# Masked copies of queries one batch earlier in ScalarE's order, in the first attention of a two-layer transformer kernel

## The chip, the core and the metric

The kernel runs on one core of a Trainium2 chip. The metric is the device time of one execution, in microseconds (us), smaller is better. The core has five engines that run beside each other, each working through its own list of instructions in the order written: TensorE (PE in the profile; PEld is its weight load) multiplies matrices into PSUM, VectorE (DVE) and ScalarE (ACT) read PSUM and the on-chip memory, GpSimd (POOL) reads the on-chip memory only, and SyncE (SP) issues most of the transfers. Engines meet only at semaphores: an instruction waits until a count has been reached.

## The reference, cut to what matters

Two layers, each an attention and a feed-forward part, run over x of 8 batches x 128 tokens x 256 features. The change lies in the first attention, whose keys and values come from a second input, the context:

```python
# layer 0, attention: 16 heads of 16 features, 8 batches, 128 queries, 128 keys
q = (x @ wq.T).reshape(B, L, NH, HD)
k = (memory_tokens @ wk.T).reshape(B, M, NH, HD)
v = (memory_tokens @ wv.T).reshape(B, M, NH, HD)
attn = jnp.einsum('blhd,bmhd->bhlm', q, k) * scale
attn = jnp.where(memory_mask[:, None, None, :], attn, -jnp.inf)
attn = jax.nn.softmax(attn, axis=-1)
out = jnp.einsum('bhlm,bmhd->blhd', attn, v).reshape(B, L, C)
out = out @ wo.T
gate = jax.nn.sigmoid(x @ wg.T)
return gate * out

# layer 0, feed-forward: the weights are rounded to -scale, 0, +scale in groups of 64
scale = jnp.clip(jnp.mean(jnp.abs(w_g), axis=-1, keepdims=True), 1e-08, None)
q = jnp.clip(jnp.round(w_g / scale), -1, 1)
w_hat = (q * scale).reshape(w.shape)
```

Layer 1 (a retention-like attention and a feed-forward part with 4-bit weights) follows behind it.

## The kernel before, in words

Each engine's program is written out by hand. Most matrix products run in three passes, on numbers split into a high and a low part. In the first attention the 16 heads of a batch lie 16 rows apart, so that two heads share a strip of 32 rows; to multiply one of them alone, the queries are copied with every second group of 16 rows set to zero. ScalarE makes these **masked copies** of the high part (`masked_high_queries`, tile `qhm`, line 490, two instructions for a batch), GpSimd those of the low part (`qlm`, line 343). Both have two buffers, used by turns for even and odd batches.

A first loop over the batches finds the maximum of each row of scores (line 739). The second loop, which the change touches, computes in one turn for batch b:

- TensorE (function at line 1110 and following): the transposed scores of batch b+1 (`scores_transposed`, four products of line 1121 and 24 of line 1126, into four banks), the value products of the first half of batch b (`weighted_values`, line 1151), the back transpose of batch b-1 (line 1164), the value products of the second half of b, a group mean of feed-forward weights (`group_means`, line 1136), and two products of zeros that only keep the array busy (`fill`, line 1003).
- ScalarE: the exponential of the first half of batch b (`exponentials`, line 518, 128 x 1024 from two banks into `pt`), a copy of the values of batch b-1 out of PSUM (`copy_values`, `avt`, line 483), a copy of group means (`copy_means`, `tmn`, line 511), the exponential of the second half, and then, in the turns that have them, the magnitudes (`tab`, line 498), the masked copies and the signs (`tsg`, line 503) of a quarter of the raw feed-forward weights (`traw`).
- VectorE: the division of the values of batch b-1 by their sums (lines 755 to 761), and steps of the rounding of the feed-forward weights (lines 768 to 786).
- GpSimd: the masked copy of the low part of the queries of batch b+2 (line 343), once the scores of batch b have read its buffer.
- SyncE: the transfer of the next quarter of raw weights into `traw`, once the signs have read the one before.

Three pairs of banks hold the halves of the transposed scores by turns. So the scores of batch b+1, which fill two pairs, may start once the first exponential of batch b is done, the mask rows are there and both masked copies of queries of b+1 exist. Of these counts, line 1121 waits for `exp_done`, `qhm_ready` and `qlm_ready`. A group mean waits for `t_abs`, which the magnitudes raise, and for `att_done`, which VectorE's division raises. The back transposes of the values lead to the output product (line 995), which comes behind the loop.

Of the kernel before, what the change touches and what calls it, by code (L numbers as in the profile page):

```python
# [18 lines left out]
B = 8  # L19
# [39 lines left out]
def build(nc, t):  # L59
    ctx = ExitStack()  # L60
    with ctx:
# [169 lines left out]
        def toks(b):  # L231
            return slice(b * P, (b + 1) * P)

        def pair_bank(turn):

            return 2 * (turn % 3)
# [173 lines left out]
        def _(act):  # L410
# [67 lines left out]
            def copy_values(b):  # L478

                act.wait_ge(av_full, 2 * b + 2)  # L480
                if b >= 1:
                    act.wait_ge(rows_full, b)
                act.activation(avt[:, :], bank[7], ACT.Copy).then_inc(av_copied, 1)

            def masked_high_queries(b):

                if b >= 2:
                    act.wait_ge(st_full, b - 1)
                for e in range(2):
                    act.activation(qhm[:, b % 2, :, e, :], qh[:, :, toks(b)].bitcast(F32), ACT.Copy,  # L490
                                   scale=par[:, e:e + 1]).then_inc(qhm_ready, 1)

            def magnitudes(g):
                act.wait_ge(in_tern, 16 * (g + 1))
                if g >= 3:
                    act.wait_ge(t_done, g - 2)

                act.activation(tab[:, g % 3, :], traw[:, :], ACT.Abs).then_inc(t_abs, 1)

            def signs(g):  # L500
                if g >= 2:
                    act.wait_ge(t_done, g - 1)
                act.activation(tsg[:, g % 2, :], traw[:, :], ACT.Sign).then_inc(t_sign, 1)

            def copy_means(k):

                act.wait_ge(t_mean, k + 1)
                g = k // 3
                if g >= 3:
                    act.wait_ge(t_done, g - 2)  # L510
                act.activation(tmn[:, g % 3, k % 3 * CH:(k % 3 + 1) * CH], means_bank(k), ACT.Copy).then_inc(t_copied, 1)

            def exponentials(u):
                p = pair_bank(UNITS + u)
                act.wait_ge(st_full, u // 2 + 1)
                if u >= 2:
                    act.wait_ge(av_full, u - 1)
                act.activation(pt[:, u % 2, :, :].rearrange("p h q -> p (h q)"),  # L518
                               ps[:, p:p + 2, :].rearrange("p a n -> p (a n)"), ACT.Exp,
                               bias=maskb[:, u // 2:u // 2 + 1], scale=SCALE).then_inc(exp_done, 1)  # L520
# [16 lines left out]
            for b in range(B):  # L537
                exponentials(2 * b)
                if b == 0:
                    copy_means(5)  # L540
                else:
                    copy_values(b - 1)
                if b - 1 in MEANS_IN_EXPS:
                    copy_means(MEANS_IN_EXPS[b - 1])
                exponentials(2 * b + 1)
                if b in (0, 3):
                    magnitudes(2 if b == 0 else 3)
                if 1 <= b and b + 1 < B:
                    masked_high_queries(b + 1)
                if b in (2, 4):  # L550
                    signs(2 if b == 2 else 3)
            xt_high(1, [0])
# [907 lines left out]
```

## Time and profile before

| | us |
|---|---|
| median of three runs (lowest, highest) | 392.72 (389.58, 394.72) |
| profiled execution, as a run | 389.26 |
| its span on the core | 387.4 |

| engine | busy us in the span | share |
|---|---|---|
| TensorE | 334.4 | 86% |
| VectorE | 273.5 | 71% |
| ScalarE | 154.4 | 40% |
| GpSimd | 104.6 | 27% |

TensorE is the busiest by far over the whole span, but that is a mean over stages: in the first attention it is often idle, in the feed-forward parts it hardly ever is. The granted clock is the share of TensorE's full 2.4 GHz that it was given; over a short stretch it is 1.00 or 0.50 (1.2 GHz), and values between are means over both.

### The profile page before, as it was taken

How to read it: one execution, taken by the hardware profiler on the slowest of the kernel's cores; microseconds unless marked ns; L12 is line 12 of the kernel's file. 1: busy time of each engine (PE TensorE's matmuls, PEld its weight loads, DVE VectorE, ACT ScalarE, POOL GpSimd, SP SyncE). 2: the span in 40 equal slices, each digit the busy share in tenths (PEclk: the TensorE clock that was granted, in tenths of full speed). 3: DMA queues.
4: the chain of work that ended last, by engine and by line, in shares of the span. 5: the costliest groups of instructions: out<-in, count | busy, mean ns of one | idle time of the engine just before them, and what ended most of it. 6: DMA issues, size and time to landing. Idle time of an engine off the chain costs nothing.

```text
span 387.4 us, 5949 instructions
## 1 busy us (share of the span) xinstructions
PE 334.4 (86%) x2248; PEld 273.4 (71%) x2256; DVE 273.5 (71%) x486; ACT 154.4 (40%) x224; POOL 104.6 (27%) x77
## 2 busy tenths in 40 slices
PE   7868977665789799998993876999999999999995
PEld 5766745443566578887783465888888888888884
DVE  2697994643267878887969599759577775957774
ACT  4564686757442655553352213432131212213120
POOL 1084432111000244455364141130321303032130
PEclk9999996768769999999999789999999999999999
DMA  7800220200000400000001100020220202020003
GB/s 239 330 3 0 83 81 3 83 0 2 2 2 4 158 4 0 0 0 2 1 0 33 50 0 3 0 81 5 77 61 22 83 0 81 8 73 0 0 0 108
DMA packets 7101, 16.29 MB, mean 42 GB/s; under 512 B 808, under 2 KB 3240, under 8 KB 7080
## 3 DMA queue, kind: packets, MB, share of 16 engines
q1 hardware_dynamic: 5304, 14.56, 12.1%
q10 hardware_dynamic: 1776, 1.44, 1.2%
q8 instruction: 14, 0.23, 0.3%
q14 instruction: 7, 0.06, 0.1%
HBM read 14.95 MB, written 1.05 MB: 41 GB/s over the span
## 4 chain that ended last, share of the span: by engine, by line
PE 61%; DVE 18%; issue 9%; ACT 9%; POOL 2%; another core or an unknown queue 0%; DVEq 0%; ACTq 0%; POOLq 0%
PE ps L1241 11%; PE ps L1242 11%; PE ps L1245 8%; PE ps L1257 6%; PE ps L1258 6%; PE ps L1260 4%; PE ps L1151 2%; ACT pt L518 2%; DVE stats L672 2%; DVE mx L739 2%; PE ps L995 2%; PE ps L1126 2%; PE ps L1164 2%; DVE xtl L695 1%; PE ps L997 1%
## 5 line engine op out<-in xcount | busy, mean ns | idle before, releaser
L852 DVE TENSOR_TENSOR mid<-ps,gact 128x512 f32<-128x512 f32 x48 | 33.1, 690 | 42.3 <-PE ps L1245 34.6
L388 POOL TENSOR_TENSOR sll<-wf,slh 128x1536 fp32r<-128x1536 f32 x9 | 31.8, 3529 | 104.2 <-ACT slh L412 104.2
L632 ACT ACTIVATE gact<-ps 128x512 f32<-128x512 f32 x32 | 19.2, 600 | 90.8 <-PE ps L1245 90.8
L1241 PE MATMUL ps<-xth,slh 128*128 128x512 f32 x128 | 50.7, 396 | 0.0
L1242 PE MATMUL ps<-xtl,slh 128*128 128x512 f32 x128 | 50.6, 395 | 0.0
L1245 PE MATMUL ps<-xth,sll 128*128 128x512 f32 x128 | 50.5, 395 | 0.0
L1257 PE MATMUL ps<-slh,hidh 128*128 128x256 f32 x128 | 36.2, 282 | 0.1
L1258 PE MATMUL ps<-slh,hidl 128*128 128x256 f32 x128 | 36.0, 281 | 0.0
L1260 PE MATMUL ps<-sll,hidh 128*128 128x256 f32 x128 | 36.0, 281 | 0.0
L858 DVE TENSOR_TENSOR hidl<-mid,hidh 128x512 fp32r<-128x512 f32 x48 | 34.2, 712 | 1.7
L313 POOL TENSOR_TENSOR rs<-va,mhalf 128x4 f32<-128x4 f32 x10 | 10.3, 1026 | 86.4 <-DVE va L678 86.4
L856 DVE CAST hidh<-mid 128x512 fp32r<-128x512 f32 x48 | 31.4, 653 | 1.6
L370 POOL TENSOR_TENSOR acc<-acc,sq 128x512 f32<-128x512 f32 x17 | 22.1, 1305 | 27.9 <-ACT sq L573 27.9
L1245 PEld LDWEIGHTS ps<-xth,sll 128*128 128x128 f32 x128 | 24.1, 188 | 5.7
L1241 PEld LDWEIGHTS ps<-xth,slh 128*128 128x128 f32 x128 | 24.2, 189 | 4.4
L1242 PEld LDWEIGHTS ps<-xtl,slh 128*128 128x128 f32 x128 | 24.1, 189 | 4.3
L1241 PE MATMUL ps<-xth,slot 128*128 128x512 f32 x64 | 25.6, 399 | 0.9 <-DVE xtl L695 0.9
L1257 PEld LDWEIGHTS ps<-slh,hidh 128*128 128x128 f32 x128 | 24.1, 188 | 1.9 <-DVE hidl L858 0.5
L1242 PE MATMUL ps<-xtl,slot 128*128 128x512 f32 x64 | 25.2, 394 | 0.0
L1258 PEld LDWEIGHTS ps<-slh,hidl 128*128 128x128 f32 x128 | 24.2, 189 | 1.4
L1260 PEld LDWEIGHTS ps<-sll,hidh 128*128 128x128 f32 x128 | 24.2, 189 | 0.0
L518 ACT ACTIVATE pt<-ps,maskb 128x1024 f32<-128x1024 f32 x16 | 17.8, 1113 | 15.5 <-PE ps L1151 15.5
(180 smaller groups left out, 788.8 us busy)
## 6 DMA issues: line engine op xcount, KB each, us to landing
packed<-in_packed SPq DMA_DIRECT2D x9, 384.0 KB
scl<-in_scl SPq DMA_DIRECT2D x9, 384.0 KB
traw<-in_tern SPq DMA_DIRECT2D x4, 768.0 KB, 4.3
ct<-in_ctx SPq DMA_DIRECT2D x2, 512.0 KB, 6.9
x<-in_x ACTq DMA_DIRECT2D x2, 512.0 KB, 12.4
out<-x SPq DMA_DIRECT2D x4, 256.0 KB, 2.3
w<-in_w SPq DMA_DIRECT2D x1, 768.0 KB, 8.6
w<-in_w SPq DMA_DIRECT2D x1, 640.0 KB, 10.1
```

The source lines that it names most:

```text
L370: pool.tensor_tensor(acc[:, 1 - u % 2, :], acc[:, 1 - u % 2, :], sq[:, u % 2, :], ALU.add).then_inc(f["acc_done"], 1)
L388: pool.tensor_tensor(sll[:, slot, :, :], wf[:, :, :], slh[:, slot, :, :].bitcast(F32), ALU.subtract).then_inc(f["slot_ready"], 1)
L518: act.activation(pt[:, u % 2, :, :].rearrange("p h q -> p (h q)"), ps[:, p:p + 2, :].rearrange("p a n -> p (a n)"), ACT.Exp, bias=maskb[:, ...
L852: dve.tensor_tensor(mid[:, u % 2, :], bank[2 * (u % 2) + 1], gact[:, u % 2, :], ALU.mult).then_inc(f["pair_free"], 1)
L856: dve.tensor_copy(hidh[:, u % 2, :], mid[:, u % 2, :]).then_inc(f["hi_done"], 1)
L858: dve.tensor_tensor(hidl[:, u % 2, :], mid[:, u % 2, :], hidh[:, u % 2, :].bitcast(F32), ALU.subtract).then_inc(f["hid_ready"], 1)
L1241: pe.matmul(out, wts[0], xth[:, e, cols(c)], start=(e == 0), stop=False)
L1242: mm = pe.matmul(out, wts[0], xtl[:, e, cols(c)], start=False, stop=last and passes == 2)
L1245: mm = pe.matmul(out, wts[1], xth[:, e, cols(c)], start=False, stop=last)
L1257: pe.matmul(out, hi, wts[0], start=False, stop=False, skip_group_check=True)
L1258: mm = pe.matmul(out, lo, wts[0], start=False, stop=False, skip_group_check=True)
L1260: mm = pe.matmul(out, hi, wts[1], start=False, stop=False, skip_group_check=True)
```

## The change

In ScalarE's program for the second loop, the masked copies that follow the second exponential of batch b are now those of batch b+2, not b+1, and they come ahead of the magnitudes, not behind them. Batches 0 and 1 get theirs ahead of the loop, as before. So the pairs for batches 2 to 7 move from turns 1 to 6 into turns 0 to 5. No other engine's list changes.

```diff
                 exponentials(2 * b + 1)
+                if b + 2 < B:
+                    masked_high_queries(b + 2)
                 if b in (0, 3):
                     magnitudes(2 if b == 0 else 3)
-                if 1 <= b and b + 1 < B:
-                    masked_high_queries(b + 1)
                 if b in (2, 4):
                     signs(2 if b == 2 else 3)
```

ScalarE in the first turn (b = 0), behind the copy of a group mean and the second exponential (`pt`): `qhm` are the masked copies, here those of batch 2, `tab` the magnitudes, and the last row is the first exponential of batch 1.

```order
 L511 ACTIVATE tmn<-ps 128x512 [waits t_mean]
 L518 ACTIVATE pt<-ps,maskb 128x1024 [waits st_full]
+L490 ACTIVATE qhm<-qh,cst 128x2x128 [waits st_full]
+L490 ACTIVATE qhm<-qh,cst 128x2x128
 L498 ACTIVATE tab<-traw 128x1536 [waits in_tern]
 L518 ACTIVATE pt<-ps,maskb 128x1024 [waits av_full,st_full]
```

The first turn had no masked copies; now it has a pair, between the exponential and the magnitudes.

ScalarE in the fourth turn (b = 3). The pair of `qhm` that stays here was for batch 4 and is now for batch 5.

```order
 L518 ACTIVATE pt<-ps,maskb 128x1024 [waits av_full,st_full]
-L498 ACTIVATE tab<-traw 128x1536 [waits t_done,in_tern]
 L490 ACTIVATE qhm<-qh,cst 128x2x128 [waits st_full]
 L490 ACTIVATE qhm<-qh,cst 128x2x128
+L498 ACTIVATE tab<-traw 128x1536 [waits t_done,in_tern]
 L518 ACTIVATE pt<-ps,maskb 128x1024 [waits av_full,st_full]
 L483 ACTIVATE avt<-ps 128x512 [waits rows_full,av_full]
```

The magnitudes moved behind the copies; the exponential of batch 4 follows them instead.

TensorE from the end of the second turn (b = 1), the same before and after: value products, group mean, fill, and the transposed scores of batch 3, whose first instruction holds the waits.

```order
L1151 MATMUL ps<-pt,vp 32x128 [waits exp_done]
L1151 MATMUL ps<-pt,vp 32x128 x7
L1136 MATMUL ps<-tab,groupb 128x512 [waits t_copied,t_abs,att_done]
L1003 MATMUL ps<-zero_r 128x512 [waits exp_done]
L1003 MATMUL ps<-zero_r 128x512
L1121 MATMUL ps<-mrow,sel 128x512 [waits qhm_ready,mrow_done,qlm_ready,exp_done,max_done]
```

Nothing moved here: what changes is when `qhm_ready` reaches the count that line 1121 wants.

## Rows read from the trace of the kernel before

**Rows 1.** The page's slices (40 equal ones): busy tenths of TensorE; granted clock.

```profile
PE   7868977665789799998993876999999999999995
...
...
PEclk9999996768769999999999789999999999999999
```

**Rows 2.** The view of waits, 50 to 125 us: total us, times, longest us.

```profile
POOL qlm L343 <- PE ps L1126: 34.7, 6, 8.6
...
PE ps L1121 <- ACT qhm L490: 14.9, 6, 3.6
```

**Rows 3.** The timeline, TensorE: start, duration, instruction, count, idle before and releaser.

```profile
63.84 0.51 PE L1121 MATMUL ps<-mrow,sel 32*128 32x512 f32 x4 [2.37 <-ACT qhm L490]
...
71.33 0.51 PE L1121 MATMUL ps<-mrow,sel 32*128 32x512 f32 x4 [2.22 <-ACT qhm L490]
...
80.54 0.80 PE L1121 MATMUL ps<-mrow,sel 32*128 32x512 f32 x4 [3.59 <-ACT qhm L490]
...
85.73 0.81 PE L1003 MATMUL ps<-zero_r 128*128 128x512 f32 x2
88.87 0.80 PE L1121 MATMUL ps<-mrow,sel 32*128 32x512 f32 x4 [2.32 <-ACT qhm L490]
...
96.82 0.51 PE L1121 MATMUL ps<-mrow,sel 32*128 32x512 f32 x4 [2.22 <-ACT qhm L490]
...
103.28 0.80 PE L1121 MATMUL ps<-mrow,sel 32*128 32x512 f32 x4 [2.22 <-ACT qhm L490]
```

**Rows 4.** The timeline, ScalarE, from the fourth and the seventh turn.

```profile
78.02 1.48 ACT L498 ACTIVATE tab<-traw 128x1536 bf16<-128x1536 f32 x1
79.39 0.90 ACT L490 ACTIVATE qhm<-qh,cst 128x256 fp32r<-128x256 f32 x2
...
98.73 1.11 ACT L518 ACTIVATE pt<-ps,maskb 128x1024 f32<-128x1024 f32 x1 [2.16 <-PE ps L1151]
...
100.63 0.60 ACT L511 ACTIVATE tmn<-ps 128x512 bf16<-128x512 f32 x1 [0.20 <-remote]
101.12 1.11 ACT L518 ACTIVATE pt<-ps,maskb 128x1024 f32<-128x1024 f32 x1
102.12 0.90 ACT L490 ACTIVATE qhm<-qh,cst 128x256 fp32r<-128x256 f32 x2
```

**Rows 5.** The timeline, ScalarE, in the first two turns.

```profile
57.28 1.12 ACT L518 ACTIVATE pt<-ps,maskb 128x1024 f32<-128x1024 f32 x1
58.34 1.48 ACT L498 ACTIVATE tab<-traw 128x1536 bf16<-128x1536 f32 x1
59.73 1.10 ACT L518 ACTIVATE pt<-ps,maskb 128x1024 f32<-128x1024 f32 x1
...
62.67 0.92 ACT L490 ACTIVATE qhm<-qh,cst 128x256 fp32r<-128x256 f32 x2
```

**Rows 6.** The timeline, TensorE, mean and fill ahead of the scores of batch 2.

```profile
60.06 1.41 PE L1003 MATMUL ps<-zero_r 128*128 128x512 f32 x2
```

**Rows 7.** The page's transfers: issues, KB each, median us from issue to landing.

```profile
traw<-in_tern SPq DMA_DIRECT2D x4, 768.0 KB, 4.3
```

**Rows 8.** The view of stretches: bounds, length, busy us (instructions) by engine, clock, transfers.

```profile
62.00:63.00 1.00, 0.00 (x0) 0.00 (x0) 0.00 (x0) 1.00 (x2) 0.00 (x0) 1.00 0.00 0
106.00:107.00 1.00, 1.00 (x12) 0.70 (x4) 0.00 (x0) 0.50 (x1) 0.00 (x0) 0.50 0.00 0
96.82:103.28 6.46, 3.76 (x66) 2.59 (x68) 2.37 (x5) 4.09 (x6) 0.00 (x0) 0.94 0.00 0
57.01:114.50 57.49, 39.33 (x501) 27.58 (x507) 27.35 (x46) 35.51 (x48) 5.72 (x5) 0.73 0.06 19
```

**Rows 9.** The timeline, VectorE's divisions for batches 4 and 5; TensorE's output product.

```profile
99.22 0.18 DVE L755 TENSOR_SCALAR den<-ps 128x16 f32<-128x16 f32 x1 [5.54 <-PE ps L1164]
...
107.45 0.17 DVE L755 TENSOR_SCALAR den<-ps 128x16 f32<-128x16 f32 x1 [4.64 <-PE ps L1164]
...
114.50 0.35 PE L995 MATMUL ps<-w0h,xth 128*128 128x256 f32 x1 [0.93 <-DVE xtl L695]
```

## The prediction, with its working

> **What bounds the kernel now.** I read the page's slices first, for where TensorE is idle. In [rows 1] its busy tenths stand at 5 to 8 in slices 7 to 12, about 58 to 116 us, and the granted clock at 6 to 8 tenths: this is the loop over the eight batches of the first attention. Next comes the view of the waits from 50 to 125 us [rows 2]. TensorE stood idle 14.9 us in front of the transposed scores (line 1121), six times, and each time the last to come was the masked copy of the queries on ScalarE (line 490). GpSimd's copies of the low parts waited for TensorE, so they are always early.
>
> Then the timeline of TensorE gives the six places [rows 3]: the scores of batches 2 to 7 start at 63.84, 71.33, 80.54, 88.87, 96.82 and 103.28 us, behind waits of 2.37, 2.22, 3.59, 2.32, 2.22 and 2.22 us, together 14.94. So from the first of these starts to the last 39.44 us pass, of which 12.57 are waits and 26.87 are TensorE's own work with its smaller waits. In one such turn of ScalarE [rows 4] it takes a group mean at 100.63, the second exponential at 101.12 and the copies at 102.12, and the scores follow at 103.28. The scores of batch b+1 overwrite the banks of the first exponential of batch b and nothing of the second; what they need besides is the copy. Today that copy stands in the queue behind the second exponential, so TensorE waits for an exponential whose result it doesn't need yet.
>
> **The change part by part.** *Copies one batch earlier.* The number of copies stays: six pairs, each 0.90 to 0.92 us as a row and 0.80 as a pitch, since rows on ScalarE overlap by 0.1 (78.02 + 1.48 against 79.39) [rows 4, 5]. A pair for batch b+2 now follows the second exponential of batch b. Its own wait (transposed scores of b finished) has been met already, since that exponential waited for the same count; so nothing queues behind a new wait on ScalarE. The other buffer is read by the scores of b+1 and isn't touched. When TensorE reaches the scores of b+2, their copies are one turn old. Removed: the six waits, 14.94 us, all on the path, less whatever is late next.
>
> *The first turn.* ScalarE is busy without a gap here [rows 5]: exponential at 57.28, magnitudes at 58.34, exponential at 59.73, copies at 62.67. Now the copies for batch 2 go in at 58.34, the magnitudes end at 58.34 + 0.80 + 1.48 = 60.62, the third exponential starts at 60.53 and ends at about 61.6. TensorE's group mean waits for the magnitudes, and its mean and fill took 1.41 us from 60.06 [rows 6]; from 60.62 they end at about 62.0. The scores of batch 2 start there rather than at 63.84: 1.84 saved of 2.37, so 0.53 stays. **14.94 - 0.53 = 14.4 us.**
>
> *Magnitudes behind the copies in the fourth turn.* In the kernel before they stand ahead of the copies (78.02, then 79.39) [rows 4], and the scores paid for them (the 3.59 us). Afterwards the copies no longer hold up the scores of the next batch, and the magnitudes are wanted only by the group mean at that turn's end, after scores, two value products and a back transpose. At the low clock these outlast them. At the high clock ScalarE becomes the bound in the three turns that carry a magnitude or a sign: two exponentials of 1.00 as pitch, two copies out of the banks of 0.50, the masked copies 0.80, and 1.37 come to 5.17 us [rows 4], against 4.24 of TensorE (below), so 3 x 0.93 = 2.8 us. The sign that frees the raw weights also moves nearer to the next magnitudes: between them lie 1.00 + 0.50 + 0.50 + 1.00 + 0.80 = 3.8 us of ScalarE, and the reload on SP's queue takes 4.3 us from issue to landing [rows 7] and about 0.1 to issue, so 0.6 us more. New waits: 0 at the low clock, 3.4 us at the high one. No queue gains or loses a DMA; SP, GpSimd and VectorE keep their orders.
>
> *The clock.* The price of the 26.87 us that stay depends on TensorE's granted clock. In [rows 8] the clock is 1.00 (2.4 GHz) while TensorE does nothing at 62 to 63 us, and 0.50 (1.2 GHz) while it is fully busy at 106 to 107: the fall comes after the idle stretch and hits the work behind it. Without its wait the turn from 96.82, granted 0.94 in the mean, is 6.46 - 2.22 = 4.24 us. The turn from 80.54 is 8.33 - 2.32 = 6.01; its fill ran high (0.81 us at 85.73 [rows 3]); with the low one's 1.41 [rows 6] it is 6.61. Five turns all high: 21.2, a gain of 5.7 on the 26.87. All low: 33.05, a loss of 6.2. The end of the stage also leans on it: from the last scores to VectorE's division for batch 5 it is 107.45 - 103.28 = 4.17 us at the low clock, and 99.22 - 96.82 = 2.40 at the high one; VectorE is then busy without a gap until the output product at 114.50 [rows 9], so the high clock would give 1.8 us more there. The idle stretches that remain are 0.4 to 1.6 us instead of 2.2 to 3.6, which speaks for more of the high clock.
>
> The Trainium skill ("TensorE: Matmul & The Clock Gate", section "Part 1: The HAM clock gate") says that the throttled state is the default and activity releases it. The rows of busy TensorE at 0.50 show that the release lags behind the activity, so I don't follow the rule to the end; taken alone it would put the whole stage high and give the first rival's time.
>
> **Sum.** High end: 14.4 + 5.7 - 3.4 + 1.8 = 18.5 us. Low end: 14.4 - 6.2 = 8.2. With the clock as it was and no new wait: 14.4. The middle of the ends is 13.4, and the shorter gaps lean to the high side; I take 14.4. The profiled execution took 389.26 us (span 387.4), so **389.26 - 14.4 = 374.9 us**. It is just below the fastest of the three runs shown (389.58) and 3.5 below their median of 392.72; a median of the changed kernel may stand above its own fast executions in the same way, which widens the upper end. After the stage nothing waits for an absolute time: every later wait in the chain is for work that moves along.
>
> **The rivals.** *TensorE stays at the high level through the stage.* For it: the gaps shrink by the six waits. Against: the turn from 96.82 ran high, and 106 to 107 us was at 0.50 all the same [rows 8]. ScalarE then sets three turns. 389.26 - 18.5 = 370.8 us. *Low level through the stage, TensorE the bound.* For it: 106 to 107 us was at 0.50 with TensorE fully busy. Against: the turn from 96.82 was granted 0.94 with wider gaps in it than will remain. 389.26 - 8.2 = 381.1 us.
>
> *Slower: the copies were only the last named of several waits, and the magnitudes decide.* Line 1121 waits for five counts, the first exponential and GpSimd's copies among them. If another of these let the scores go about where the copy does now, nothing is gained, and the magnitudes, 0.80 us later in two turns, are paid where group means wait for them: 389.26 + 2 x 0.80 = 390.9 us. It decides if the scores of batch 3 still start over 2 us behind the fill. Against it: the copies end 0.26 us ahead of the start at 103.28 (102.12 + 0.90), the first exponential of that turn ended at 98.73 + 1.11 = 99.84 [rows 4], and GpSimd's copies wait 34.7 us for TensorE [rows 2]. *The change does nothing*, 389.3 us: the order of ScalarE's instructions does differ, so only a cover that I don't see could bring this about.
>
> **How the numbers follow.** The likeliest, a mixed clock at 374.9 us (372 to 379): 0.55. All high, 370.8: 0.2. All low, 381.1: 0.15. Slower by the magnitudes, 390.9: 0.04. Nothing, 389.3: 0.06. The range takes in both ends of the clock, 370.8 less 0.8 for small rounding of pitches, and 381.1 with part of the 3.5 between profile and median: 370 to 383. Faster or slower by 2% of the median, about what a measurement of this kernel can tell from no change, is below 384.9 or above 400.6. The first three cases lie below the former: 0.9, and I keep 0.02 back for a slow median: faster 0.88, same 0.11, slower 0.01.
>
> **What would show it.** The wait of line 1121 for line 490 is gone. The scores of batch 2 start at about 62.0 us, and the pitches between the six starts are 4.2 to 6.6 us instead of 6.5 to 9.2. The output product starts at about 100 us instead of 114.5. ScalarE's magnitudes in the fourth turn stand behind the copies, perhaps with a short wait for the reload. The granted clock of the stage is at or above the 0.73 of before [rows 8]. The forecast is wrong if a wait of 2 us returns in front of line 1121 under another name (the first exponential, the group mean's magnitudes), or if TensorE's matmuls of the stage all run at half rate.

## The result and the profile after

The changed kernel takes 375.61 us (median of four runs, 371.50 to 377.08) against 392.34 us of the kernel before: **0.9541 of its time, 95% interval 0.943 to 0.9652**. (The ratio leaves out runs over 1.5% above the fastest, here the highest of the four; the medians alone give 0.957.) Its profiled execution took 371.50 us, with a span of 369.7. That is 17.8 us less than the profiled execution of the kernel before, and 16.7 us between the medians.

In the page's slices (to be read against [rows 1]) the granted clock shows no low stretch any more: it stands at 9 tenths from the seventh to the twelfth slice. TensorE's busy tenths stay at 5 to 8 there, as it still waits, in a shorter stage:

```profile
PE   7859895868678999989957758999999999999995
...
PEclk9989999999999999999996999999999999999999
```

The timeline of TensorE gives the starts of the transposed scores of batches 1 to 7, and of the output product behind the loop. The seven rows of line 1121 answer to those of [rows 3]:

```profile
58.73 0.51 PE L1121 MATMUL ps<-mrow,sel 32*128 32x512 f32 x4 [2.14 <-ACT pt L518]
...
63.40 0.51 PE L1121 MATMUL ps<-mrow,sel 32*128 32x512 f32 x4 [0.19 <-issue]
...
67.57 0.50 PE L1121 MATMUL ps<-mrow,sel 32*128 32x512 f32 x4
...
72.55 0.50 PE L1121 MATMUL ps<-mrow,sel 32*128 32x512 f32 x4
...
78.11 0.50 PE L1121 MATMUL ps<-mrow,sel 32*128 32x512 f32 x4 [0.17 <-issue]
...
83.26 0.51 PE L1121 MATMUL ps<-mrow,sel 32*128 32x512 f32 x4 [0.20 <-issue]
...
87.42 0.51 PE L1121 MATMUL ps<-mrow,sel 32*128 32x512 f32 x4
...
96.76 0.36 PE L995 MATMUL ps<-w0h,xth 128*128 128x256 f32 x1 [2.91 <-DVE xtl L695]
```

The six waits for the masked copies are gone; the 2.14 us ahead of batch 1 stood there before, as 2.15. The turns between the starts of batches 1 to 7 take 4.67, 4.17, 4.98, 5.56, 5.15 and 4.16 us, where they took 6.83, 7.49, 9.21, 8.33, 7.95 and 6.46. From here on, "the stage" is the time from the scores of batch 1 to the output product: 57.49 us before (57.01 to 114.50), 38.03 after. "The end" is its last part, from the scores of batch 7 on: 11.22 before, 9.34 after.

What TensorE waits for instead, by the view of the waits from 50 to 108 us (total us, times, longest):

```profile
PE ps L1136 <- DVE xn L761: 4.9, 5, 1.6
...
PE ps L1136 <- ACT tab L498: 1.4, 1, 1.4
...
PE ps L1121 <- issue: 0.6, 3, 0.2
```

The largest is new: the group mean of a turn (line 1136) waits for VectorE's division (line 761), 4.9 us in five turns.

The view of stretches splits the whole span at the two ends of the stage (columns as in [rows 8]); the fourth row is the fourth turn. First after, then the kernel before, whose own stage is in [rows 8]:

```profile
0.00:58.73 58.73, 46.79 (x328) 37.56 (x329) 41.64 (x75) 34.24 (x48) 22.75 (x29) 0.97 0.35 118
58.73:96.76 38.03, 27.45 (x507) 19.30 (x507) 29.31 (x46) 34.01 (x48) 5.82 (x5) 1.00 0.09 28
96.76:369.70 272.94, 248.48 (x1422) 208.35 (x1422) 204.71 (x366) 84.66 (x129) 76.17 (x43) 0.98 0.10 30
72.55:78.11 5.56, 3.78 (x69) 2.57 (x68) 5.39 (x9) 5.04 (x8) 1.04 (x1) 1.00 0.31 125
```

```profile
0.00:57.01 57.01, 45.38 (x328) 36.24 (x330) 41.40 (x75) 34.27 (x48) 22.76 (x29) 1.00 0.37 121
...
114.50:387.40 272.90, 249.73 (x1422) 209.62 (x1422) 204.80 (x366) 84.67 (x129) 76.12 (x43) 0.98 0.10 30
```

The stage gives 19.46 us. The work ahead of it took 1.72 us longer (granted 0.97 against 1.00), the work behind it 272.94 against 272.90: together 17.70, the difference of the spans. The loss ahead of the stage is not the change's: all the other profiles below, those of the kernel before with six fills and with the order alone among them, start the stage at 58.66 to 59.88 us, so the 57.01 of the one profile before is the early one. In the stage the clock went from 0.73 to 1.00, so TensorE's busy time there fell from 39.33 to 27.45 us for the same products, and its idle time from 18.16 to 10.58. In the fourth turn, the longest, both VectorE (5.39) and ScalarE (5.04) are busy for nearly all of the 5.56 us, and TensorE for 3.78.

Which of the two came last can be read from ScalarE. Each start of the scores also needs the first exponential of a batch; these are the three for the scores of batches 2, 5 and 6:

```profile
62.18 1.12 ACT L518 ACTIVATE pt<-ps,maskb 128x1024 f32<-128x1024 f32 x1
...
76.91 1.10 ACT L518 ACTIVATE pt<-ps,maskb 128x1024 f32<-128x1024 f32 x1
...
82.03 1.13 ACT L518 ACTIVATE pt<-ps,maskb 128x1024 f32<-128x1024 f32 x1
```

They end at 63.30, 78.01 and 83.16 us, and the scores start 0.10 us behind, at 63.40, 78.11 and 83.26. So in the first, the fourth and the fifth turn ScalarE was last, by the 0.17 to 0.20 us that the rows of line 1121 give to "issue"; in the fourth and the fifth VectorE's division, for which the group mean had waited, came just ahead of it. In the third turn the exponential had ended at 72.23, 0.32 us before the scores started, and the division came last.

### The profile page after: what moved, and what is told of

Its sections match the earlier page's. It is cut to its first block, busy times and chain, and to the rows that moved or that the text cites. A ratio compares the mean times of both kernels' runs of the same rounds, so it can differ in the third digit from the quotient of the medians.

```text
span 369.7 us, 5957 instructions
## 1 busy us (share of the span) xinstructions
PE 322.7 (87%) x2256; PEld 265.2 (72%) x2256; DVE 275.7 (75%) x486; ACT 152.9 (41%) x224; POOL 104.7 (28%) x77
## 4 chain that ended last, share of the span: by engine, by line
PE 60%; DVE 23%; issue 9%; ACT 5%; POOL 3%; DVEq 0%; ACTq 0%; POOLq 0%
PE ps L1241 12%; PE ps L1242 12%; PE ps L1245 8%; PE ps L1257 6%; PE ps L1258 6%; PE ps L1260 4%; DVE stats L672 2%; DVE mx L739 2%; PE ps L995 2%; PE ps L997 2%; PE ps L996 2%; PE ps L1015 2%; DVE xtl L695 2%; PE ps L1003 1%; ACT xn L451 1%
## 5 line engine op out<-in xcount | busy, mean ns | idle before, releaser
L632 ACT ACTIVATE gact<-ps 128x512 f32<-128x512 f32 x32 | 19.2, 600 | 90.8 <-PE ps L1245 90.8
L1015 PE MATMUL ps<-cst,xn 128*128 128x128 f32 x96 | 13.4, 283 | 11.5 <-DVE xn L944 5.3
```

The costliest lines, as they stand in the source:

```text
L1015: mm = pe.transpose(bank[j][:, q * P:(q + 1) * P], src(c * BPC + q, e), ident)
```

## The experiments

Two questions were open. Which half of the change gives the gain, and how much of it is the waits, how much the clock? And what sets the turns now? Theory W says that the copies behind the second exponential held up the scores; its rival M, that the magnitudes ahead of them did. Theory C says that much of the gain is the clock. The stage is read from one profiled execution of each kernel, the ratio from its timed runs, against the kernel before timed beside it:

| kernel | stage us | of it six turns, end | clock in it | kernel, of before (95%) |
|---|---|---|---|---|
| before | 57.49 | 46.27, 11.22 | 0.73 | 1 |
| changed | 38.03 | 28.69, 9.34 | 1.00 | 0.9541 (0.943 to 0.9652) |
| order only | 56.50 | 47.15, 9.35 | 0.79 | 0.9996 (0.9961 to 1.0031) |
| two ahead only | 39.64 | 30.29, 9.35 | 0.92 | 0.9572 (0.9541 to 0.9604) |
| before, six fills | 52.97 | 43.63, 9.34 | 0.91 | 0.9884 (0.9848 to 0.992) |
| changed, no fill | 39.16 | 29.82, 9.34 | 0.87 | 0.9566 (0.9514 to 0.9617) |
| changed, VectorE relieved | 36.69 | 29.17, 7.52 | 0.95 | 0.9404 (0.9347 to 0.9462) |
| changed, ScalarE relieved | 37.80 | 28.46, 9.34 | 0.95 | 0.9431 (0.9373 to 0.9489) |
| changed, both relieved | 34.86 | 27.35, 7.51 | 0.90 | 0.9331 (0.9282 to 0.938) |
| changed, steps spread | 36.67 | 29.14, 7.53 | 0.95 | 0.9425 (0.9378 to 0.9471) |
| changed, again | 38.55 | 29.21, 9.34 | 0.96 | 0.9487 (0.9423 to 0.9552) |
| changed, GpSimd relieved | 38.33 | 28.99, 9.34 | 0.91 | 0.9531 (0.947 to 0.9593) |
| changed, last steps late | 36.73 | 29.21, 7.52 | 0.95 | 0.946 (0.9398 to 0.9521) |
| steps spread, sign late | 37.17 | 29.14, 8.03 | 0.95 | 0.9452 (0.9392 to 0.9513) |

**The order alone.**

```diff
                 exponentials(2 * b + 1)
+                if 1 <= b and b + 1 < B:
+                    masked_high_queries(b + 1)
                 if b in (0, 3):
                     magnitudes(2 if b == 0 else 3)
-                if 1 <= b and b + 1 < B:
-                    masked_high_queries(b + 1)
```

> Half of the change alone: the masked copies stay one batch ahead, but go in front of the magnitudes. Measured on the stage from the start of the scores of batch 1 to the output product: 57.49 us before, 38.03 us with the whole change. Theory W (the copies behind the second exponential hold up the scores): the six waits stay, only that of the fourth turn falls from 3.59 to about 2.2, stage about 56 us, kernel 0.995 of before, no change at 2%. Rival M (the magnitudes ahead of the copies are what costs): most of the gain is here, stage 40 to 45 us, kernel about 0.96.

The stage is 56.50 us and the kernel as fast as before. The wait for the copies stands as W says, six times, 14.3 us in all:

```profile
PE ps L1121 <- ACT qhm L490: 14.3, 6, 3.1
```

M is out: the magnitudes' place by itself gives nothing.

**Two batches ahead alone.**

```diff
                 if b in (0, 3):
                     magnitudes(2 if b == 0 else 3)
-                if 1 <= b and b + 1 < B:
-                    masked_high_queries(b + 1)
+                if b + 2 < B:
+                    masked_high_queries(b + 2)
```

> The other half alone: copies two batches ahead, but behind the magnitudes. Theory W: the waits for the copies go as with the whole change; the magnitudes are ready 0.80 us sooner in the first and the fourth turn, which the group mean of the first turn can use (1.40 us of waiting there) and the fourth cannot, since the raw weights land late (0.52 us): stage 37 to 39 us, kernel 0.95 to 0.96 of before. Rival M: stage about 56 us, kernel 0.99 to 1.00.

The whole gain is here, 0.9572 against 0.9541 with intervals that overlap. The stage, 39.64 us, is a little longer than expected; its clock was 0.92, not 1.00.

**The clock alone: before, with more fill.**

```diff
-FILL_MAX, FILL_EXP = 4, 2
+FILL_MAX, FILL_EXP = 4, 6
```

> The kernel before with six products of zeros instead of two in each turn, inside the 2.2 us in which TensorE waits. Theory C (a large part of the gain is TensorE's clock, which the idle stretches cost): if the fill keeps the clock at 1.00, five turns fall from 39.44 to about 33.8 us (4.24 each and the 12.57 of waits, part of them now filled), the end of the stage by about 1.8, the first turn by about 1: stage 48 to 51 us, kernel about 0.98 of before. Theory W without C (only the waits count): stage 57 to 58 us, kernel 1.00.

The clock rose to 0.91 and the stage fell by 4.5 us, between the two expectations; 0.9884 is a small gain that the interval shows:

```profile
58.81:111.78 52.97, 37.20 (x525) 27.05 (x531) 27.26 (x46) 35.68 (x48) 5.84 (x5) 0.91 0.06 20
```

In the timeline of TensorE a turn (here the second) reads: six products of zeros in 1.73 us, then still 1.30 us of waiting for the copies. At the end of the next turn the wait even grew to 3.88 us; the raw weights landed late for the faster turns, and the magnitudes ahead of those copies waited 1.1 us for them:

```profile
69.58 1.73 PE L1003 MATMUL ps<-zero_r 128*128 128x512 f32 x6 [0.48 <-DVE xn L761]
72.62 0.51 PE L1121 MATMUL ps<-mrow,sel 32*128 32x512 f32 x4 [1.30 <-ACT qhm L490]
...
81.66 0.50 PE L1121 MATMUL ps<-mrow,sel 32*128 32x512 f32 x4 [3.88 <-ACT qhm L490]
```

So the waits bind even where TensorE runs at full speed. Four turns of this kernel, the second, third, fifth and sixth, ran at 1.00 throughout and took 6.45, 9.04, 6.45 and 6.46 us; the same turns of the changed kernel, at the same level, took 4.17, 4.98, 5.15 and 4.16, together 9.94 us less. The clock alone, at 0.91, gives about a quarter of the stage's 19.5 us; the rest comes only with the copies.

**The changed kernel without the fill.**

```diff
-FILL_MAX, FILL_EXP = 4, 2
+FILL_MAX, FILL_EXP = 4, 0
```

> The changed kernel without the products of zeros in these turns. If the shortened waits alone keep the clock: granted clock of the stage still near 1.00, stage 36.5 to 38 us (0.43 us less in the turns that TensorE sets, nothing in those that ScalarE or VectorE set), kernel 0.95 of before. If the fill is what keeps it: clock of the stage 0.6 to 0.8, stage 42 to 48 us, kernel 0.96 to 0.98.

Neither branch held. The clock did fall, to 0.87, yet the stage is 39.16 us and the kernel as fast as with the fill.

The scores now wait 10.7 us in all for the first exponential of a turn, which ScalarE reaches no sooner:

```profile
PE ps L1121 <- ACT pt L518: 10.7, 6, 2.2
```

A lower clock costs little where another engine sets the pace. That left open which engine it is. Theory S names ScalarE, theory V VectorE, on whose division the group means wait.

**VectorE relieved.** Four rounding steps like this one:

```diff
-                    dve.tensor_tensor(mean, mean, mag, ALU.subtract).then_inc(t_step, 1)
+                    dve.tensor_tensor(mean[:, 0:16], mean[:, 0:16], mag[:, 0:16], ALU.subtract).then_inc(t_step, 1)
```

> The changed kernel with four of the six rounding steps of the feed-forward weights on VectorE cut to 16 of 1536 columns; the rounded weights are so left out. Theory S (behind the change ScalarE's list sets the turns): six turns from the scores of batch 1 to those of batch 7 stay at 28.7 us less at most 0.5, and only the end of the stage (9.34 us), where VectorE is busy without a gap, falls by about 1.8. Theory V (VectorE's divisions behind the rounding steps set them, as the waits of the group means for its division say: 4.9 us): 4.9 less 5 x 0.44 of these go, six turns 26 us.

The end fell by 1.82 us, as expected. The wait for the division fell from 4.9 us to 1.9, in four turns (it stands at the fill's line here):

```profile
PE ps L1003 <- DVE xn L761: 1.9, 4, 0.5
```

But the six turns did not shorten: 29.17 us. The fifth of them ran at a granted 0.70, with TensorE busy for 5.19 of its 5.67 us:

```profile
78.96:84.63 5.67, 5.19 (x66) 3.73 (x67) 0.85 (x3) 5.67 (x9) 1.04 (x1) 0.70 0.00 0
```

The low level does not explain why that turn is no shorter. ScalarE works through it without a gap, and its first exponentials

```profile
77.76 1.10 ACT L518 ACTIVATE pt<-ps,maskb 128x1024 f32<-128x1024 f32 x1
...
82.88 1.13 ACT L518 ACTIVATE pt<-ps,maskb 128x1024 f32<-128x1024 f32 x1
```

end at 78.86 and 84.01 us, 5.15 apart, which is the same turn's length in the changed kernel. The scores, which started at 78.96, could not have started again much before 84.1. V alone is out.

**ScalarE relieved.** In the magnitudes, and likewise in the signs from the third quarter on:

```diff
-                act.activation(tab[:, g % 3, :], traw[:, :], ACT.Abs).then_inc(t_abs, 1)
+                c = slice(0, 16 if g >= 3 else TG)
+                act.activation(tab[:, g % 3, c], traw[:, c], ACT.Abs).then_inc(t_abs, 1)
```

> The changed kernel with ScalarE's last magnitudes and last two signs cut to 16 columns, three instructions of 1.48 us in the third, fourth and fifth turn; these weights are so left out. Theory S: 3 x 1.3 us less of ScalarE, six turns 25 to 26 us. Theory V: the divisions come no sooner, six turns stay above 28 us. If both engines stand at the same length: 0.3 to 0.8 us less, as in the run with VectorE relieved.

The six turns take 28.46 us, 0.23 less, with 3.4 us less of ScalarE's work in the stage. The starts of batches 3 to 6 (lines stand two higher here, 1121 at 1123) lie 4.98, 4.90 and 5.40 us apart, all at the high level:

```profile
67.83 0.50 PE L1123 MATMUL ps<-mrow,sel 32*128 32x512 f32 x4
...
72.81 0.50 PE L1123 MATMUL ps<-mrow,sel 32*128 32x512 f32 x4
...
77.71 0.50 PE L1123 MATMUL ps<-mrow,sel 32*128 32x512 f32 x4
...
83.11 0.51 PE L1123 MATMUL ps<-mrow,sel 32*128 32x512 f32 x4
```

In these turns TensorE now waits for VectorE's division alone, 1.30, 1.21 and 1.70 us; by the view of the waits, from 50 to 108 us:

```profile
PE ps L1005 <- DVE xn L763: 5.2, 5, 1.7
```

S alone is out as well: with either engine relieved, the other holds the turns.

**Both relieved.**

> Both reliefs together: the rounding steps on VectorE and the last magnitudes and signs on ScalarE at 16 columns, these parts left out. If both engines set the turns at nearly the same length: now TensorE sets them, 4.2 us each at the high clock, six turns 4.7 + 5 x 4.2 = 25.7 us, 3 us less than the whole change, more than the two single reliefs together. Under S it is no better than the relief of ScalarE alone, under V no better than that of VectorE alone.

Now the last four of the six turns take 4.17 us each. The three that carry magnitudes or signs come to 12.51 us against 15.69 in the changed kernel, 3.18 less, where one relief alone gave 0.41 at most:

```profile
64.45 0.80 PE L1123 MATMUL ps<-mrow,sel 32*128 32x512 f32 x4
...
70.12 0.51 PE L1123 MATMUL ps<-mrow,sel 32*128 32x512 f32 x4
...
74.29 0.51 PE L1123 MATMUL ps<-mrow,sel 32*128 32x512 f32 x4
...
78.46 0.50 PE L1123 MATMUL ps<-mrow,sel 32*128 32x512 f32 x4
...
82.63 0.51 PE L1123 MATMUL ps<-mrow,sel 32*128 32x512 f32 x4
...
86.80 0.51 PE L1123 MATMUL ps<-mrow,sel 32*128 32x512 f32 x4
```

The six turns are 27.35 rather than the expected 25.7, as the first two took 5.00 and 5.67 us (the scores at 64.45 ran in 0.80 us instead of 0.51, the low level's length). Both of these ran at the low level for a part (0.66 and 0.70 granted). With that, the case is settled: behind the change ScalarE's and VectorE's lists are nearly equally long in these three turns, and TensorE's 4.2 us come next.

**GpSimd relieved.** In the changed kernel three rounding steps on VectorE take 1.68 to 1.83 us where others take 0.96. In the timeline each of them meets a masked copy of the low part on GpSimd; first VectorE, then GpSimd:

```profile
69.21 1.68 DVE L779 TENSOR_TENSOR tmn<-tab,tmn 128x1536 bf16<-128x1536 bf16 x1
...
74.08 1.69 DVE L771 TENSOR_TENSOR tmn<-tmn,tab 128x1536 bf16<-128x1536 bf16 x1
...
79.48 1.83 DVE L786 TENSOR_TENSOR tern<-tmn,tsg 128x1536 bf16<-128x1536 bf16 x1
```

```profile
68.94 1.14 POOL L343 TENSOR_TENSOR qlm<-ql,cst 128x512 fp32r<-128x512 f32 x1 [3.14 <-PE ps L1126]
73.92 1.04 POOL L343 TENSOR_TENSOR qlm<-ql,cst 128x512 fp32r<-128x512 f32 x1 [3.84 <-PE ps L1126]
79.46 1.04 POOL L343 TENSOR_TENSOR qlm<-ql,cst 128x512 fp32r<-128x512 f32 x1 [4.51 <-PE ps L1126]
```

The experiment cuts GpSimd's copies:

```diff
+                if b >= 2:
+                    pool.tensor_tensor(qlm[:, b % 2, 0, 0, 0:16], ql[:, 0, toks(b)][:, 0:16].bitcast(F32),
+                                       par[:, 0:1].broadcast_to([P, 16]), ALU.mult).then_inc(qlm_ready, 1)
+                    return
```

> The changed kernel with GpSimd's masked copies of the low parts of batches 2 to 7 cut to 16 columns; those low parts are so left out. If VectorE's rounding steps of 1.68 to 1.83 us instead of 0.96, three in the turns 2 to 4, are held up by GpSimd's copy that runs at the same time, all three fall to 0.96 to 1.0 us; the divisions behind them then come 0.7 us sooner, and the turns gain 0.2 to 0.4 us each until ScalarE holds them: six turns 28 to 28.6 us. If the long rows have another cause, they stay. Kernel 0.95 of before in both cases.

The same steps then take 0.96 us, the first two beside copies of 0.33 and 0.22 us; the third met no copy in this profile. First VectorE, then GpSimd:

```profile
69.53 0.96 DVE L783 TENSOR_TENSOR tmn<-tab,tmn 128x1536 bf16<-128x1536 bf16 x1
...
73.92 0.96 DVE L775 TENSOR_TENSOR tmn<-tmn,tab 128x1536 bf16<-128x1536 bf16 x1
...
78.63 0.96 DVE L790 TENSOR_TENSOR tern<-tmn,tsg 128x1536 bf16<-128x1536 bf16 x1
```

```profile
69.24 0.33 POOL L344 TENSOR_TENSOR qlm<-ql,cst 128x16 fp32r<-128x16 f32 x1 [3.93 <-PE ps L1130]
73.79 0.22 POOL L344 TENSOR_TENSOR qlm<-ql,cst 128x16 fp32r<-128x16 f32 x1 [4.21 <-PE ps L1130]
```

So the long rows come from GpSimd's copy. The third turn fell from 4.98 to 4.55 us. The six together did not (28.99 us; the fourth took 6.17, and the scores at its end ran in 0.80 us, at the low level), nor did the kernel's time.

**Three versions that compute everything.** One moves VectorE's last four rounding steps behind the low part of the first half of the attention's output:

```diff
-                3: [(2, k) for k in range(4)], 4: [(2, 4), (2, 5)], 6: [(3, k) for k in range(4)], 7: [(3, 4), (3, 5)]}
+                3: [(2, k) for k in range(4)], 4: [(2, 4), (2, 5)], 6: [(3, 0), (3, 1)]}
...
             xt_low(1, [0])
+            for k in range(2, 6):
+                ternary_weights(3, k)
```

> The changed kernel with only VectorE's last four rounding steps moved behind the low part of the first half of the attention's output. The end of the stage falls from 9.34 to about 7.5 us; the six turns stay at 28.7 us at a full clock. Later work is not held up, since VectorE waits there for TensorE: kernel 1.5 to 2 us less than the changed one, about 0.950 of before. Rival: the end of the rounding becomes what the feed-forward waits for, and the kernel is no faster than the changed one.

The end fell from 9.34 to 7.52 us. The output product waits 1.09 us for VectorE instead of 2.91.

The second spreads the steps besides; the third also moves the last signs:

```diff
+WEIGHT_STEPS = {0: [(0, k) for k in range(4)], 1: [(0, 4), (0, 5), (1, 0)], 2: [(1, 1), (1, 2), (1, 3)],
+                3: [(1, 4), (1, 5), (2, 0)], 4: [(2, 1), (2, 2), (2, 3)], 5: [(2, 4), (2, 5)], 6: [(3, 0), (3, 1)]}
...
-                if b in (2, 4):
+                if b in (2, 6):
                     signs(2 if b == 2 else 3)
```

> A version that computes everything: the changed kernel with VectorE's rounding steps spread at three a turn over the turns 1 to 4 and two in turn 5, and the last four put behind the low part of the first half of the attention's output, where VectorE now waits 3.7 us for TensorE. The output product then starts when that low part is ready, about 1.5 us sooner; the six turns gain 0 to 0.5 us under S, up to 1.5 under V. Stage 36 to 37 us against 38.03, kernel 0.945 to 0.955 of before. Rival: the steps moved to the end delay the division of batch 7 and what follows it by as much, and nothing is gained.

> The version with VectorE's steps spread and the last four put later, and besides ScalarE's last signs moved from the fifth to the seventh turn, which has no masked copies and no group mean to copy. The fifth turn falls from 5.2 to about 4.2 us, the seventh grows by at most 0.4: stage about 36 us, kernel 2.5 to 3.5 us below the changed one, 0.940 to 0.947 of before. Rival: in the seventh turn the signs delay the last exponentials by their 1.37 us, and it is as fast as without the move.

Spreading alone kept the shorter end and gained nothing in the turns (29.14 us), as S and V together would have it: ScalarE holds them then. With the signs moved, the end grew by 0.5 us, and the fifth turn stayed at 5.60 us instead of the expected 4.2. It ran at 0.70, and TensorE was busy for 5.12 us of it:

```profile
78.48:84.08 5.60, 5.12 (x66) 3.64 (x67) 1.69 (x4) 4.74 (x8) 1.04 (x1) 0.70 0.01 3
```

**The changed kernel again**, timed beside three of the kernels above (GpSimd relieved, last steps late, steps spread with the sign late):

> The changed kernel once more, on the chip of the next three and timed beside them: 0.95 to 0.96 of before. If the clock's part is no steady one, its stage lies between 38 and 40 us.

Its profiled execution was a longer one, 376.84 us. The stage is 38.55 us all the same, with the fifth turn at 0.70; the 277.06 us behind it are 4.1 more than in the first profile:

```profile
97.94:375.00 277.06, 255.00 (x1422) 215.74 (x1422) 205.03 (x366) 84.88 (x129) 76.16 (x43) 0.96 0.10 30
78.77:84.42 5.65, 5.17 (x66) 3.72 (x67) 3.13 (x6) 5.65 (x9) 1.08 (x1) 0.70 0.00 0
```

By the medians of these runs the changed kernel takes 374.26 us, with the last steps late 372.99, with steps spread and the sign late 371.97. The last is 2.3 us below the changed one, but the intervals of the ratios overlap widely, so this second gain is seen in the end's 1.8 us and not shown in the kernel's time.

## Why the prediction came out, and which steps failed

The forecast was 374.9 us, the median is 375.61, and the sign and the size held. The number came out in part by errors that offset each other. Its steps, one by one:

- **The six waits.** Held. Line 1121 waits for line 490 no more, and the two halves of the change, run apart, show that the distance of two batches does it.
- **The first turn.** Held: 0.53 us was said to stay of 2.37. Counted from the scores of batch 1, the turn fell by 2.16 us where 1.84 was expected; the mean and fill took 0.82 us at the high clock, not the 1.41 of [rows 6], so that not they but ScalarE's third exponential, which ended at 63.30 us, came last.
- **The clock.** This step failed. The likeliest case kept the clock as it was, 0.73. In the three profiles of stages with the whole change or its second half the clock is 0.92 to 1.00, and the first profile is the first rival in all parts of the stage: 2.16 us in the first turn (1.84), 15.42 in the five turns behind it (12.57 + 5.7 - 3.4 = 14.9 was its sum), 1.88 in the end (1.8), together 19.46 against 18.5. Its 371.50 us in all (370.8) hold 1.72 us of loss ahead of the stage that no sum had. I had weighed the turn behind 96.82 us, which fell to 0.50 in spite of a good clock, too high: that turn still had a wait of 2.2 us in it.
- **VectorE at no cost.** This step failed too. The sum behind 374.9 took no new wait, as it kept the clock as it was; for the high clock 3.4 us were put on ScalarE alone, and VectorE's list was named as unchanged and left at nothing. ScalarE's price was right: the three turns lie 15.69 - 12.51 = 3.18 us above TensorE's pace, and ScalarE's list alone keeps them there when VectorE is relieved. But VectorE's list alone costs nearly as much, 15.28 - 12.51 = 2.77 us with ScalarE relieved, partly since GpSimd's copies now fall on its rounding steps. So the cure that the working suggests, a shorter list on ScalarE, would have given 0.41 us in these turns.
- **The raw weights.** Held: 0.6 us of waiting was expected for the magnitudes of the fourth turn, and it is 0.52 by ScalarE's timeline:

```profile
75.52 1.48 ACT L498 ACTIVATE tab<-traw 128x1536 bf16<-128x1536 f32 x1 [0.52 <-DMA traw<-in_tern]
```

- **The sum against the base.** 14.4 us were taken off the profiled execution of 389.26, which lies 3.1 us below the median of 392.34. The gain between medians is 16.7 us here and 19.2 in the later timing (393.43 against 374.26). So the forecast met the median by luck in part: a gain that was too small by 2 to 5 us was taken from a base that was low by 3. The remark that a median may stand above the profile was right for the changed kernel as well (375.61 against 371.50), and in the longer execution that was profiled, 4.1 of the 5.3 us by which its span is longer lie behind the stage.
- **The other rivals.** A low clock throughout did not come, not even without the fill (0.87). The slower rival is out: no wait of 2 us took the place of the six in front of line 1121.

## What to carry to other kernels

Where an engine waits for the last of several small results, look at which of them stands in a queue behind work that the waiting engine doesn't need yet; making it one turn earlier costs only a buffer that may be there already. Before costing such an edit, add up every other engine's list for a turn: the one that comes next sets what is gained, and two lists of nearly the same length have to be shortened together. Fill for the clock took 4.5 us off this stage where TensorE's own work made up most of a turn, and about 1 us where other engines' lists set the turns.

## What the runs showed of the hardware

A full-length row of VectorE with two operands in on-chip memory grew from 0.96 to 1.68 us and more where a copy of 1.04 to 1.14 us ran on GpSimd, and fell back to 0.96 when that copy was cut. In the kernel with VectorE relieved, a step of only 16 columns, 0.16 to 0.17 us elsewhere, took 0.92 us beside such a copy and ended 0.02 us behind it; first VectorE, then GpSimd:

```profile
74.72 0.92 DVE L771 TENSOR_TENSOR tmn<-tmn,tab 128x16 bf16<-128x16 bf16 x1
```

```profile
74.58 1.04 POOL L343 TENSOR_TENSOR qlm<-ql,cst 128x512 fp32r<-128x512 f32 x1 [3.71 <-PE ps L1126]
```

The Trainium skill ("SBUF — State Buffer", section "SBUF: two separate sides") says that the two engines share a pair of ports as an exclusive lock, so that one blocks the other. The rows agree: the short step was held until the copy's end, and each of the three long steps (69.21, 74.08 and 79.48 us) ends 0.81 us behind its copy, which is most of a whole step.

Six products of zeros instead of two in each turn took the stage's granted clock from 0.73 to 0.91 and 4.5 us off it; without any fill, but with the waits gone, it is 0.87, in a stage that is 1.1 us longer. The Trainium skill ("TensorE: Matmul & The Clock Gate", section "Part 1: The HAM clock gate") says that activity releases the throttle. The rows agree here, and better than I had allowed for: with the waits gone the level held at 1.00 through all of the stage in one profile, and fell for single turns in others, such as the fifth at 0.70. What decides between the two stays open: ahead of the group mean of the fourth turn TensorE waited 1.61 us in the first profile of the changed kernel, where the level held, and 1.63 us in the second, where it fell to 0.50 behind that wait.
